# Attention and feed-forward on eight cores: the norm of o taken with positions on the partitions

## The chip, the cores and the metric

The program runs on the 8 cores of one Trainium2 chip, each with a share of the batch of its own and no traffic between cores. The metric is the device time of the slowest core in us, as the median of several executions. The profile shows one execution on its slowest core. A core's engines each work through a queue of their own, in order: TensorE (PE) multiplies matrices into the banks of PSUM, VectorE (DVE), ScalarE (ACT) and GpSimd (POOL) work element by element, SyncE (SP) issues the transfers. GpSimd reads no PSUM here: all its operands lie in SBUF.

## The reference

For each of 32 batches x is [64, 512] (64 channels, 512 positions), and so is ctx:

```
LN(x)  = (x - mean) / sqrt(var + 1e-5)                    over the 512 positions
q = softmax_over_d(Wq LN(x)) * 64^-0.5                    8 heads of d = 64
k = softmax_over_n(Wk ctx),   v = Wv ctx
o = Wo (context of k and v, applied to q) + bo            [64, 512]
x1 = x + o / max(norm of o over the 64 channels, 1e-12) * g * sqrt(64)
W  = U_top diag(relu(S_top*alpha+beta)) Vh_top + U_tail diag(S_tail) Vh_tail
     + U_r diag(S_r) diag(relu(D)) R Vh_r                 [512, 512]
y  = x1 + LN(x1) W^T + bias
```

Every core has four batches, as two pairs; a pair is one tile of 128 partitions (two batches of 64 channels) by 512 positions.

## The kernel before, in words

The order on each engine is written out by hand, in four lists of steps with numbers: TENSOR_ORDER, SCALAR_ORDER, VECTOR_ORDER, POOL_ORDER (lines 57 to 100). Each engine walks its list; a step waits for the semaphores it names and then issues its instructions. So an instruction that waits holds up all that stand behind it in its list.

There are three stages, laid over each other.

- K side, 16 units (batch, tile of two heads): k_logit (PE), k_maximum (DVE), k_exponent (ACT), k_turn (PE: eight transposes, each of 64 rows, into the two halves of ps_kt), k_copy (ACT). From these m_product (K times ctx), m_copy, g_product (times VO = Wv Wo, built once by vo_product and scaled by vo_scale on DVE) and g_normal (DVE) make G, one matrix for each pair.
- Q side, 16 units (batch, 128 positions): q_logit (PE), q_maximum, q_subtract (DVE), q_exponent (ACT), q_total, q_inverse (DVE), q_norm (POOL), q_turn (PE: four transposes of 128x128 into ps_qt), q_copy (ACT) into qT. o_all (pair 0) and o_part (pair 1, in three parts: two chunks of 128 positions, one, one) multiply G and qT into o, with 128 rows (two batches of 64 channels) and positions along the free dimension.
- The W side, which needs no input of the others: v_sum, v_centre, v_high, u_high (ACT), v_low (POOL), u_low and the rank_ steps (DVE) split the factors into two parts each; w_product0 to 15 on PE multiply them, three products each and a fourth with every fourth one; w_high and w_low split W.

The part around the change is the tail of each part n of o (n = 0: all of pair 0; n = 1, 2, 3: the parts of pair 1). o_square and o_bias (ACT, both add bo as a bias for each partition) read o from PSUM. As the norm runs over the 64 channels, which lie on partitions, square_sum (PE, line 528) sums the squares over the channels by a product with batch_of, giving one value for each position; ssq_clamp (DVE), norm_pow (POOL) take the power -1/2; norm_rows (PE, line 538) spreads it over the channels again by products with ident; o_normal (DVE) multiplies; residual (POOL for part 0, DVE for the others) adds the centred x; x1_turn (PE, line 547) transposes x1 and x1_high (ACT), x1_low (DVE) split it. x1_stats, x1_moments, x1_variance (DVE) and x1_rstd (POOL) give the second layer norm, x_bias and x1_bias (POOL) the sum x1 + bias. ffn_all and ffn_half (line 574) multiply the transposed x1 by W, y_sum (DVE) puts all together and SP writes y out.

Banks: part 0 of the tail uses ps_mo and ps_kt, parts 1 to 3 use ps_mo and the halves of ps_kt. w_product uses the two banks of the K logits (ps_kl), the last products ps_kl[1] and ps_q.

Of the kernel before, what the change touches and what calls it, by code (L numbers as in the profile page):

```python
# [51 lines left out]
def ordered(steps):  # L52
# [10 lines left out]
    m_product7 norm_rows0 q_logit7 g_product1 q_turn10 w_product0 w_product1 w_product2 w_product3 w_product4
    w_product5 w_product6 x1_turn0 q_turn11 w_product7 q_turn12 w_product8 w_product9 w_product10 w_product11
    w_product12 q_turn13 o_part1 o_part2 q_turn14 w_product13 w_product14 q_turn15 square_sum1 w_product15
    square_sum2 o_part3 norm_rows1 norm_rows2 ffn_all0 square_sum3 ffn_all1 ffn_all2 x1_turn1 x1_turn2 norm_rows3
    ffn_all3 ffn_half0 ffn_half1 x1_turn3 ffn_half2 ffn_half3 ffn_half4 ffn_half5 ffn_half6 ffn_half7
# [941 lines left out]
```

## Time and profile before

| | us |
|---|---|
| median of 3 runs | 90.95 (90.91 to 91.78) |
| the profiled execution | 90.15 |
| its span, slowest core | 88.6 (cores 87.4 to 88.6) |
| PE busy | 78.9 (89%) |
| DVE busy | 65.1 (74%) |
| ACT busy | 57.1 (64%) |
| POOL busy | 37.6 (42%) |
| granted clock of PE | full in every slice |

The span runs from the first instruction to the last; the time of an execution has some 1.5 us around it. The page's slices show PE at nine tenths or more in nearly all of the middle; DVE and ACT are that full only up to about 55 us. Transfers in are over by about 24 us. The chain of waits is 62% PE.

### The profile page before, as it was taken

How to read it: one execution, taken by the hardware profiler on the slowest of the kernel's cores; microseconds unless marked ns; L12 is line 12 of the kernel's file. 1: busy time of each engine (PE TensorE's matmuls, PEld its weight loads, DVE VectorE, ACT ScalarE, POOL GpSimd, SP SyncE). 2: the span in 40 equal slices, each digit the busy share in tenths (PEclk: the TensorE clock that was granted, in tenths of full speed). 3: DMA queues.
4: the chain of work that ended last, by engine and by line, in shares of the span. 5: the costliest groups of instructions: out<-in, count | busy, mean ns of one | idle time of the engine just before them, and what ended most of it. 6: DMA issues, size and time to landing. Idle time of an engine off the chain costs nothing.

```text
span 88.6 us, 2055 instructions; the slowest of 8 cores (87.4 to 88.6 us)
## 1 busy us (share of the span) xinstructions
PE 78.9 (89%) x577; PEld 49.4 (56%) x577; DVE 65.1 (74%) x143; ACT 57.1 (64%) x124; POOL 37.6 (42%) x46
## 2 busy tenths in 40 slices
...
DMA packets 2387, 5.68 MB, mean 64 GB/s; under 512 B 388, under 2 KB 900, under 8 KB 2120
## 3 DMA queue, kind: packets, MB, share of 16 engines
...
q8 instruction: 5, 0.08, 0.3%
q14 instruction: 6, 0.05, 0.2%
...
## 4 chain that ended last, share of the span: by engine, by line
PE 62%; issue 8%; DMA 8%; DVE 8%; ACT 5%; SPq 1%; DVEq 1%; POOL 1%; POOLq 1%; ACTq 0%
PE ps_kl L566 13%; PE ps_qt L490 8%; DMA x_pair<-first 8%; PE ps_q L473 7%; PE ps_mo L496 6%; PE ps_kl L419 6%; PE ps_kt L430 5%; PE ps_mo L445 4%; PE ps_kl L574 4%; PE ps_kt L496 2%; DVE vr_r L860 2%; ACT ekT L648 1%; PE ps_kt L528 1%; PE ps_mo L456 1%; PE ps_kl L569 1%
## 5 line engine op out<-in xcount | busy, mean ns | idle before, releaser
L344 POOL TENSOR_TENSOR qn<-eq,rec_q 128x512 f32<-128x512 f32 x16 | 16.5, 1042 | 26.4 <-DVE rec_q L788 22.2
L764 DVE TENSOR_REDUCE neg_max_k<-ps_kl 128x1 f32<-128x512 f32 x16 | 10.5, 681 | 6.0 <-PE ps_kl L419 5.6
L642 ACT ACTIVATE ek<-ps_kl,neg_max_k 128x512 f32<-128x512 f32 x16 | 11.0, 695 | 5.0 <-DVE neg_max_k L764 5.0
L667 ACT ACTIVATE qT<-ps_qt 128x512 f32<-128x512 f32 x16 | 9.6, 598 | 3.9 <-PE ps_qt L490 3.9
L430 PEld LDWEIGHTS ps_kt<-ident,ek 64*128 64x128 f32 x128 | 6.1, 138 | 8.6 <-issue 8.6
L648 ACT ACTIVATE ekT<-ps_kt 128x512 f32<-128x512 f32 x16 | 9.7, 603 | 1.9 <-PE ps_kt L430 1.6
L784 DVE TENSOR_REDUCE sum_q<-eq 128x8 f32<-128x512 f32 x16 | 10.3, 669 | 0.5 <-ACT eq L662 0.5
L419 PE MATMUL ps_kl<-c_in,wk_sb 64*128 64x512 f32 x32 | 9.5, 670 | 1.0 <-ACT ek L642 0.8
L490 PE MATMUL ps_qt<-ident,qn 128*128 128x128 f32 x64 | 10.3, 283 | 0.0
L473 PE MATMUL ps_q<-wq_sb,x_nrm 64*128 64x512 f32 x32 | 8.8, 627 | 1.0 <-ACT eq L659 0.7
L490 PEld LDWEIGHTS ps_qt<-ident,qn 128*128 128x128 f32 x64 | 7.0, 142 | 4.5 <-issue 3.9
L430 PE MATMUL ps_kt<-ident,ek 64*128 64x64 f32 x128 | 7.1, 228 | 1.2 <-ACT ek L642 0.7
L662 ACT ACTIVATE eq<-eq 128x512 f32<-128x512 f32 x12 | 7.3, 633 | 1.1 <-DVE eq L779 1.1
L779 DVE TENSOR_TENSOR eq<-ps_q,neg_max_f 128x512 f32<-128x512 f32 x12 | 7.9, 683 | 0.2 <-POOL qn L344 0.2
L445 PE MATMUL ps_mo<-ekT,ctxT 128*64 128x512 f32 x32 | 7.5, 601 | 0.5 <-ACT ekT L648 0.5
L773 DVE TENSOR_REDUCE neg_max_f<-ps_q 128x8 f32<-128x512 f32 x12 | 7.7, 669 | 0.0
L566 PE MATMUL ps_kl<-U_hi,V_hi 128*128 128x512 f32 x16 | 6.7, 417 | 0.5 <-DVE vr_r L860 0.5
L621 PE MATMUL ps_kt<-U_hi 128*128 128x512 f32 x12 | 5.0, 571 | 1.9 <-DVE U_hi L937 1.9
L372 POOL TENSOR_TENSOR rnorm<-ssq_c,minus_half 128x2 f32<-128x2 f32 (+2 forms) x4 | 4.1, 1017 | 5.8 <-DVE ssq_c L876 5.7
L566 PE MATMUL ps_kl<-U_lo,V_hi 128*128 128x512 f32 x16 | 6.3, 396 | 0.0
L566 PE MATMUL ps_kl<-U_hi,V_lo 128*128 128x512 f32 x16 | 6.3, 394 | 0.0
L350 POOL TENSOR_TENSOR V_lo<-v_sb,V_hi 128x512 fp32r<-128x512 f32 x4 | 5.9, 1496 | 0.9 <-ACT V_hi L682 0.9
...
## 6 DMA issues: line engine op xcount, KB each, us to landing
...
```

The costliest lines, as they stand in the source:

```text
L344: pool.tensor_tensor(qn[v % 2][:], eq[v % 3][:], rec_q[:, v, :].unsqueeze(2).to_broadcast([P, HEADS, DH]), ALU.mult).then_inc(q_norm, 1)
L419: last = pe.matmul(ps_kl[b][:], wk_sb[rows_of(b), at], c_in[rows_of(b), p, :], start=True, stop=True)
L430: last = pe.transpose(ps_kt[:, h, j * C:(j + 1) * C], ek[k % 4][r, j * P:(j + 1) * P], ident[r, r])
L445: last = pe.matmul(ps_mo[b * C:(b + 1) * C, :], ctxT[:, 2 * p + b, j, :], ekT[2 * p + b][:, j, :], start=(j == 0), stop=(j == CHUNKS - 1))
L473: last = pe.matmul(ps_q[b][:], x_nrm[rows_of(b), p, at], wq_sb[rows_of(b), :], start=True, stop=True)
L490: last = pe.transpose(ps_qt[:, t * P:(t + 1) * P], qn[v % 2][:, 2 * t:2 * t + 2, :], ident[:])
L566: pe.matmul(ps[:], a[:, r, i * P:(i + 1) * P], b[:, r, :], start=(r == 0 and a is V_hi and b is U_hi), stop=False)
L642: act.activation(ek[k % 4][:], ps_kl[k % 2][:], ACT.Exp, bias=neg_max_k[:, k:k + 1], accum_out=sum_k[:, b // 2, t, b % 2:b % 2 + 1]).then_ ...
L648: act.activation(ekT[b][:, :, t * P:(t + 1) * P].rearrange("p j (h i) -> p j h i", h=2), ps_kt[:, :, 0:BANK // 2].rearrange("p h (j i) -> ...
L667: act.activation(qT[b][:, :, j * P:(j + 1) * P], ps_qt[:].rearrange("p (t n) -> p t n", t=TILES), ACT.Copy).then_inc(q_sb, 1)
L764: dve.tensor_reduce(neg_max_k[:, k:k + 1], ps_kl[k % 2][:], AX.X, ALU.max, negate=True).then_inc(k_max, 1)
L784: dve.tensor_reduce(sum_q[:, v, :], eq[v % 3][:], AX.X, ALU.add).then_inc(q_sum, 1)
```

## The change

The norm, g and the residual of part n are formed with positions on the partitions and channels on the free dimension.

- ACT copies o from PSUM (o_copy), PE transposes it (o_turn), ACT squares the transposed tile (o_square), DVE sums the squares along the free dimension (ssq_total), clamps them, and POOL takes the power as before. square_sum, norm_rows and batch_of are gone.
- DVE multiplies the transposed o by g, now a row (o_gain). Part 0 is then multiplied by the power, spread over 64 columns (o_scale, DVE), and x is added on POOL (residual); for parts 1 to 3 residual is an instruction on DVE for each batch and chunk, 128x64, that multiplies and adds. It adds a transposed x that comes from memory as a new tensor, xT (512 KB, the last transfer in), not centred.
- x1 is thereby made in transposed form: x1_high and x1_low read it from SBUF, and x1_turn transposes it back, for x1_stats and x1_bias (now on DVE, out of PSUM). x_bias is gone; x1_low of part 0 goes to POOL.
- bo is added to G (g_bias on POOL, a row of bo / 8), g_bias standing between g_normal and the products.
- The centring and scaling of x is one instruction on DVE (x_normal), in the place of x_centre there and x_normal on ACT.
- vo_scale goes from DVE to ACT.
- The Q transposes 9 to 15 are eight transposes of 64 positions each into ps_kt, like the K transposes; 0 to 8 stay as they were.
- The second part of o uses ps_qt in the place of ps_kt[1].

```diff
 TENSOR_ORDER
-    k_turn14 o_all2 o_all3 q_turn8 k_turn15 q_logit6 rank_left0 square_sum0 q_turn9 m_product4 m_product5 m_product6
-    m_product7 norm_rows0 q_logit7 g_product1 q_turn10 w_product0 ...
+    o_all2 o_all3 k_turn14 q_logit6 k_turn15 q_turn8 rank_left0 m_product4 m_product5 m_product6 m_product7 q_turn9
+    o_turn0 q_logit7 q_turn10 g_product1 q_turn11 w_product0 ...
+WHOLE_TURNS = 9
...
             def q_turn(v):
+                if v == WHOLE_TURNS:
+                    pe.wait_ge(k_sb, UNITS)
                 for t in range(TILES):
-                    last = pe.transpose(ps_qt[:, t * P:(t + 1) * P], qn[v % 2][:, 2 * t:2 * t + 2, :], ident[:])
+                    if v < WHOLE_TURNS:
+                        last = pe.transpose(ps_qt[:, t * P:(t + 1) * P], qn[v % 2][:, 2 * t:2 * t + 2, :], ident[:])
+                    else:
+                        for h in range(2):
+                            r = slice(h * C, (h + 1) * C)
+                            last = pe.transpose(ps_kt[:, h, t * C:(t + 1) * C], qn[v % 2][r, 2 * t:2 * t + 2, :], ident[r, r])
...
+            def o_turn(n):
+                p, at, js = tail_part(n)
+                pe.wait_ge(o_ok[p], at + 1)
+                ps = x1_bank[n][:, turned_at(n)]
                 for i, j in enumerate(js):
-                    last = pe.matmul(ps[:, 2 * i:2 * i + 2], o_sq[p][:, j * P:(j + 1) * P], batch_of[:], start=True, stop=True)
-                last.then_inc(ssq_mm[p], 1)
+                    last = pe.transpose(ps[:, i * P:(i + 1) * P], o_sb[p][:, j * P:(j + 1) * P], ident[:])
+                last.then_inc(o_tr[p], 1)
-            def norm_rows(n):
-                for i, j in enumerate(js):
-                    for b in range(2):
-                        last = pe.matmul(ps[b * C:(b + 1) * C, i * P:(i + 1) * P], rnorm[:, p, j, b:b + 1].to_broadcast([P, C]),
-                                         ident[:], start=True, stop=True)
...
+            def o_copy(n):
+                act.wait_ge(o_mm[p], at + 1)
+                act.activation(o_sb[p][:, span(js)], o_bank[n][:, out_at(n)], ACT.Copy).then_inc(o_ok[p], 1)
             def o_square(n):
-                act.wait_ge(o_mm[p], at + 1)
-                act.activation(o_sq[p][:, span(js)], o_bank[n][:, out_at(n)], ACT.Square,
-                               bias=cols_sb[:, COL_BO:COL_BO + 1]).then_inc(sq_ok[p], 1)
+                act.wait_ge(o_tr[p], at + 1)
+                act.activation(o_sq[p][:, span(js)], x1_bank[n][:, turned_at(n)], ACT.Square).then_inc(sq_ok[p], 1)
...
+            def x_normal(p):
+                dve.wait_ge(x_rs, p + 1)
+                dve.tensor_scalar(x_nrm[:, p, :], x_pair[:, p, :], mv1[:, p, 0:1], rstd1[:, p:p + 1],
+                                  ALU.subtract, ALU.mult).then_inc(x_nrm_ok, 1)
+            def o_gain(n):
+                dve.wait_ge(sq_ok[p], at + 1)
+                dve.tensor_tensor(channels(o_g[p][:, span(js)]), channels(x1_bank[n][:, turned_at(n)]),
+                                  g_row[:].unsqueeze(1).to_broadcast([P, 2 * len(js), C]), ALU.mult).then_inc(og_ok[p], 1)
+            def ssq_total(n):
+                dve.wait_ge(sq_ok[p], at + 1)
+                dve.tensor_reduce(ssq[:, p, js[0]:js[-1] + 1, :].rearrange("p j b -> p (j b)"), channels(o_sq[p][:, span(js)]),
+                                  AX.X, ALU.add).then_inc(ssq_sum[p], 1)
             def residual(n):
-                dve.tensor_tensor(x1[p][:, span(js)], o_nrm[p][:, span(js)], x_cen[:, p, span(js)], ALU.add).then_inc(x1_ok[p], 1)
+                dve.wait_ge(og_ok[1], at + 1)
+                dve.wait_ge(rn_ok[1], at + 1)
+                for j in js:
+                    for b in range(2):
+                        cols = slice(j * P + b * C, j * P + (b + 1) * C)
+                        last = dve.scalar_tensor_tensor(out=x1T[1][:, cols], in0=o_g[1][:, cols], scalar=rnorm[:, 1, j, b:b + 1],
+                                                        in1=xT[:, 1, cols], op0=ALU.mult, op1=ALU.add)
...
+            def g_bias(p):
+                pool.wait_ge(gm_ok, p + 1)
+                pool.tensor_tensor(G, G, bo_row[:].unsqueeze(1).to_broadcast([P, 2 * TILES, C]), ALU.add).then_inc(g_sb, 1)
```

The order on PE ahead of the first W product, before:

```order
L430 MATMUL ps_kt<-ident,ek 128x64 x8
L473 MATMUL ps_q<-wq_sb,x_nrm 128x512 x2
L604 MATMUL ps_kl<-Bm_r,R_r 68x512
L528 MATMUL ps_kt<-batch_of,o_sq 128x2 x4
L490 MATMUL ps_qt<-ident,qn 128x128 x4
L445 MATMUL ps_mo<-ekT,ctxT 64x512 x8
L538 MATMUL ps_kt<-ident,rnorm 64x128 x8
L473 MATMUL ps_q<-wq_sb,x_nrm 128x512 x2
L456 MATMUL ps_mo<-VO,M_sb 64x128 x8
L490 MATMUL ps_qt<-ident,qn 128x128 x4
L566 MATMUL ps_kl<-U_hi,V_hi 128x512
```

and now:

```order
L427 MATMUL ps_kt<-ident,ek 128x64 x8
L489 MATMUL ps_qt<-ident,qn 128x128 x4
L597 MATMUL ps_kl<-Bm_r,R_r 68x512
L441 MATMUL ps_mo<-ekT,ctxT 64x512 x8
L493 MATMUL ps_kt<-ident,qn 128x64 x8
L532 MATMUL ps_qt<-ident,o_sb 128x128 x4
L469 MATMUL ps_q<-wq_sb,x_nrm 128x512 x2
L493 MATMUL ps_kt<-ident,qn 128x64 x8
L452 MATMUL ps_mo<-VO,M_sb 64x128 x8
L493 MATMUL ps_kt<-ident,qn 128x64 x8
L559 MATMUL ps_kl<-U_hi,V_hi 128x512
```

Here L528 of before is the square sums, L538 the rows of norms, L604 rank_left; of the change L493 is the Q transpose as halves and L532 o_turn. The square sums and norm rows are out, o_turn0 stands ahead of q_logit7, and one Q transpose more is ahead of the W products.

The order on DVE in the last part of the queue, before, from the clamp of part 1 on:

```order
L876 TENSOR_SCALAR ssq_c<-ps_mo 128x4
L905 BN_AGGR mv<-st 128x2
L876 TENSOR_SCALAR ssq_c<-ps_kt 128x2
L925 TENSOR_TENSOR W_lo<-ps_kl,W_hi 128x512 x2
L886 SCALAR_TENSOR_TENSOR qT<-ps_mo,g,qT 128x256
L886 SCALAR_TENSOR_TENSOR qT<-ps_kt,g,qT 128x128
L894 TENSOR_TENSOR qT<-qT,x_cen 128x256
L900 BN_STATS st<-qT 128x6 x2
L876 TENSOR_SCALAR ssq_c<-ps_kt 128x2
L894 TENSOR_TENSOR qT<-qT,x_cen 128x128
L900 BN_STATS st<-qT 128x6
L914 TENSOR_TENSOR x1T_lo<-ps_mo,x1T_hi 128x256
```

and of the change, from the sum of squares of part 1 on:

```order
L878 TENSOR_REDUCE ssq<-qT 128x4
L919 TENSOR_TENSOR x1b<-ps_qt,bias_bc 128x512
L924 BN_AGGR mv<-st 128x2
L872 TENSOR_TENSOR qT<-ps_mo,g_row 128x256
L884 TENSOR_SCALAR ssq_c<-ssq 128x4
L904 SCALAR_TENSOR_TENSOR qT<-qT,rnorm,xT 128x64 x4
L944 TENSOR_TENSOR W_lo<-ps_kl,W_hi 128x512
L928 TENSOR_SCALAR var<-mv 128x1
L878 TENSOR_REDUCE ssq<-qT 128x2
L884 TENSOR_SCALAR ssq_c<-ssq 128x2
L872 TENSOR_TENSOR qT<-ps_qt,g_row 128x128
```

There L886 was o_normal and L894 residual; now L878 is ssq_total, L872 o_gain, L904 residual (four instructions in its first part), L944 w_low3 and L919 x1_bias. What came to DVE by PE is now made on DVE from the squares.

The order on DVE around the split of W's first column block, before (L925 w_low, L773 q_maximum, L779 q_subtract, L921 w_high, L798 g_normal1):

```order
L925 TENSOR_TENSOR W_lo<-ps_kl,W_hi 128x512
L788 RECIPROCAL rec_q<-sum_q 128x8
L773 TENSOR_REDUCE neg_max_f<-ps_q 128x8 x2
L779 TENSOR_TENSOR eq<-ps_q,neg_max_f 128x512
L921 CAST W_hi<-ps_kl 128x512
L798 TENSOR_TENSOR G_sb<-ps_mo,rec_k 128x512
L779 TENSOR_TENSOR eq<-ps_q,neg_max_f 128x512
L925 TENSOR_TENSOR W_lo<-ps_kl,W_hi 128x512
```

and of the change, where o_scale stands (L944 w_low, L781 k_inverse, L762 q_maximum15, L787 g_normal1, L891 o_scale, L768 q_subtract):

```order
L944 TENSOR_TENSOR W_lo<-ps_kl,W_hi 128x512
L777 RECIPROCAL rec_q<-sum_q 128x8
L872 TENSOR_TENSOR o_g<-ps_qt,g_row 128x512
L781 RECIPROCAL rec_k<-sum_k 128x8
L762 TENSOR_REDUCE neg_max_f<-ps_q 128x8
L787 TENSOR_TENSOR G_sb<-ps_mo,rec_k 128x512
L891 TENSOR_TENSOR o_g<-o_g,rnorm 128x512
L768 TENSOR_TENSOR eq<-ps_q,neg_max_f 128x512 x2
L773 TENSOR_REDUCE sum_q<-eq 128x8 x2
```

Before, g_normal1 stood between the two subtracts; now g_normal1 and the scaling of part 0 both stand ahead of them, behind w_low0.

## Rows read from the trace of the kernel before

**Rows 1.** The page's part 1: busy us, share of the span, instructions
```profile
PE 78.9 (89%) x577; PEld 49.4 (56%) x577; DVE 65.1 (74%) x143; ACT 57.1 (64%) x124; POOL 37.6 (42%) x46
```

**Rows 2.** Windows: length, busy us of PE, PEld, DVE, ACT, POOL, clock
```profile
26.27:57.05 30.78, 30.78 (x237) 15.67 (x237) 27.27 (x54) 30.18 (x66) 15.20 (x14) 1.00 0.01 2
57.59:85.05 27.46, 27.46 (x188) 22.18 (x188) 18.87 (x47) 10.79 (x24) 16.02 (x18) 1.00 0.00 1
70.00:75.00 5.00, 5.00 (x47) 4.11 (x44) 0.31 (x2) 2.77 (x8) 3.14 (x3) 1.00 0.00 0
```

**Rows 3.** Chain of waits, 48 to 81 us: start, us, what
```profile
48.65 0.80 PE ps_kt L528 x8
...
57.14 0.45 issue
...
72.16 0.59 PE ps_qt L490 x4
...
74.14 0.44 PE ps_qt L490 x4
74.58 0.34 PE ps_mo L528 x4
...
75.97 0.12 PE ps_kt L528 x2
...
77.11 0.44 PE ps_mo L538 x8
77.55 0.24 PE ps_kt L538 x4
...
80.29 0.22 PE ps_mo L547 x2
...
80.62 0.37 PE ps_kt L538 x4
```

**Rows 4.** Timeline of PE, 53 to 55 us: start, us, instructions
```profile
53.35 1.04 PE L538 MATMUL ps_kt<-ident,rnorm 128*64 128x128 f32 x16
54.32 1.13 PE L473 MATMUL ps_q<-wq_sb,x_nrm 64*128 64x512 f32 x4
```

**Rows 5.** Chain of waits, K transposes between 27 and 31 us
```profile
27.94 0.39 PE ps_kt L430 x8
...
30.11 0.24 PE ps_kt L430 x8
```

**Rows 6.** Timeline of DVE, 45 us to the end
```profile
45.59 0.74 DVE L853 SCALAR_TENSOR_TENSOR Bm_r<-r_sb,r_tmp,Bm_r 4x512 fp32r<-4x512 f32 x1
...
55.47 1.65 DVE L860 SCALAR_TENSOR_TENSOR vr_r<-r_sb,vr_mean,vr_r 4x512 fp32r<-4x512 f32 x1
57.16 2.32 DVE L823 SCALAR_TENSOR_TENSOR U_lo<-u_sb,cols_sb,U_hi 128x512 fp32r<-128x512 f32 x2
...
67.08 0.68 DVE L925 TENSOR_TENSOR W_lo<-ps_kl,W_hi 128x512 fp32r<-128x512 f32 x1
67.67 0.69 DVE L900 BATCH_NORM_STATS2 st<-x 128x6 f32<-128x512 f32 x1
...
85.00 0.88 DVE L934 SCALAR_TENSOR_TENSOR ek<-ps_q,rstd,x1b 128x256 f32<-128x256 f32 x2 [0.49 <-PE ps_q L574]
```

**Rows 7.** Timeline of POOL, 54 to 60 us
```profile
54.88 3.39 POOL L350 TENSOR_TENSOR V_lo<-v_sb,V_hi 128x512 fp32r<-128x512 f32 x2 [0.43 <-ACT V_hi L682]
```

**Rows 8.** Groups by form: busy us, mean ns, idle before
```profile
L358 POOL TENSOR_TENSOR x<-o_nrm,x_cen 128x512 f32<-128x512 f32 x1 | 1.3, 1292 | 2.2 <-DVE o_nrm L886 2.2
...
L372 POOL TENSOR_TENSOR rnorm<-ssq_c,minus_half 128x4 f32<-128x4 f32 x1 | 1.0, 1020 | 2.2 <-DVE ssq_c L876 2.2
...
L758 DVE TENSOR_SCALAR VO<-ps_mo 64x256 f32<-64x256 f32 x2 | 0.8, 417 | 0.0
...
L886 DVE SCALAR_TENSOR_TENSOR qT<-ps_kt,g,qT 128x128 f32<-128x128 f32 x2 | 0.7, 342 | 0.0
...
L886 DVE SCALAR_TENSOR_TENSOR qT<-ps_mo,g,qT 128x256 f32<-128x256 f32 x1 | 0.5, 483 | 0.1
```

More of the change, by code:

```diff
@@ L63 @@
[L63 to L67, printed above, removed]
+    warm_up0 k_logit0 warm_up1 k_turn0 k_logit1 k_turn1 q_logit0 vo_product0 k_turn2 q_shift0 k_logit2 q_shift1
@@ L68 @@
+    w_product6 w_product7 w_product8 w_product9 w_product10 w_product11 x1_turn0 q_turn12 o_part1 q_turn13
+    w_product12 o_turn1 q_turn14 w_product13 w_product14 w_product15 q_turn15 o_part2 o_part3 o_turn2 x1_turn1
+    ffn_all0 o_turn3 ffn_all1 ffn_all2 ffn_all3 ffn_half0 x1_turn2 x1_turn3 ffn_half1 ffn_half2 ffn_half3 ffn_half4
+    ffn_half5 ffn_half6 ffn_half7
 """)
 SCALAR_ORDER = ordered("""
-    k_exponent0 k_exponent1 k_copy0 x_normal0 k_copy1 k_exponent2 k_exponent3 k_copy2 q_exponent0 q_exponent1
@@ L76 @@
-    v_high0 v_high1 q_copy9 v_sum3 v_centre2 m_copy1 v_high2 v_centre3 v_high3 u_high2 u_high3 q_exponent11
-    q_exponent12 w_high0 q_exponent13 q_copy10 q_copy11 x1_high0 q_exponent14 q_copy12 q_exponent15 q_copy13 o_bias1
-    w_high2 o_square1 o_square2 q_copy14 o_bias2 q_copy15 w_high3 o_square3 o_bias3 x1_high1 x1_high2 x1_high3
+    k_exponent0 k_exponent1 k_copy0 k_copy1 k_exponent2 k_exponent3 k_copy2 q_exponent0 q_exponent1 k_copy3
+    k_exponent4 k_exponent5 vo_scale0 vo_scale1 k_copy4 q_exponent2 q_exponent3 k_copy5 q_copy0 k_exponent6
@@ L79 @@
+    u_high3 o_square0 q_exponent12 q_exponent13 w_high0 q_exponent14 q_copy11 q_copy12 w_high2 q_exponent15 o_copy1
+    q_copy13 o_square1 x1_high0 q_copy14 q_copy15 w_high3 o_copy2 o_square2 o_copy3 o_square3 x1_high1 x1_high2
+    x1_high3
 """)
 VECTOR_ORDER = ordered("""
-    k_maximum0 k_maximum1 x_stats0 x_moments0 x_variance0 x_centre0 k_maximum2 k_maximum3 vo_scale0 vo_scale1
-    q_maximum0 q_maximum1 k_maximum4 k_maximum5 q_total0 q_total1 q_inverse0 q_maximum2 q_maximum3 k_maximum6
@@ new lines @@
+    q_maximum13 rank_split0 q_subtract12 q_subtract13 q_total11 u_low0 rank_rest0 q_inverse11 rank_split1
+    q_maximum14 u_low1 u_low2 u_low3 ssq_total0 q_total12 ssq_clamp0 w_low0 q_inverse12 o_gain0 k_inverse1
+    q_maximum15 g_normal1 o_scale0 q_subtract14 q_subtract15 q_total13 q_total14 q_inverse13 w_high1 w_low1
+    x1_stats0 q_inverse14 q_total15 w_low2 q_inverse15 ssq_total1 x1_bias0 x1_moments0 o_gain1 ssq_clamp1 residual1
+    w_low3 x1_variance0 ssq_total2 ssq_clamp2 o_gain2 x1_stats1 ssq_total3 ssq_clamp3 o_gain3 x1_low1 residual2
```

262 lines of the change are left out of this document (124 added, 138 removed).

## The prediction, as it was put on record

> **What bounds the kernel now.** I read the page's first part first. TensorE (PE) is busy 78.9 of 88.6 us, VectorE (DVE) 65.1, ScalarE (ACT) 57.1, GpSimd (POOL) 37.6 [rows 1]. A share says nothing of a stage, so the windows come next: from 26.27 to 57.05 us PE is busy for 30.78 of 30.78 us, and from 57.59 to 85.05 for 27.46 of 27.46. In the first stretch ACT and DVE are nearly full too (30.2 and 27.3); in the second DVE has 18.9 and between 70 and 75 us only 0.3 [rows 2]. So the program is one unbroken stream of matrix work, in which every us taken from PE comes off the time, as long as the other queues keep up. The chain of waits says the same: it is PE nearly throughout, with one break at 57.14, where PE stood for vr_r, the last operand of the W products [rows 3]. The span ends 3.55 us behind the last matmul of 85.05: two y sums on DVE (85.00, 0.88) and the last transfer of the output [rows 6].
>
> The profiled execution took 90.15 us with a span of 88.6; the median of the runs is 90.95. I work on the span and take the difference off the median. One per cent (0.9 us) is about what a measurement of this kernel can tell.
>
> **What PE loses and gains.**
> - Removed, the square sums: 0.80 for eight matmuls of part 0, then 0.34, 0.12 and 0.12: 1.38 us [rows 3].
> - Removed, the rows of norms: about 0.97 for part 0 (53.35 to the next group's start at 54.32) [rows 4], then 0.44, 0.24 and 0.37 [rows 3]: 2.02 us.
> - Added, o_turn: the same transposes as x1_turn, whose two of 128x128 take 0.22 [rows 3]: eight for 0.9 us.
> - Changed, the Q transposes 9 to 15: four of 128x128 take 0.59 or 0.44 [rows 3], seven such groups 3.6 us by the mean. As halves they have the form of a K transpose (eight of 64 rows each), which takes 0.39 or, behind a logit product, 0.24 [rows 5]: about 0.31, so 2.2 us, 1.4 us less (0.9 if all were 0.39, 1.9 if all were 0.24). If halves did not run in pairs the gain would be nothing, a rival below.
> Sum for PE: -1.38 - 2.02 + 0.9 - 1.4 = -3.9 us.
>
> **The front, up to 42 us.** x_normal moves from ACT to DVE, and takes there the place of x_cen, an instruction of the same size, but right behind the power on POOL: DVE now stands for that power, with k_maximum2 and 3 behind it, which ACT reads only when its first K copies are done. vo_scale (four of 0.42, 1.7 us [rows 8]) goes from DVE to ACT, behind k_exponent5. I followed both queues with the present durations: q_maximum0 comes 0.8 us earlier, then k_copy4 some 0.5 later, as ACT has the four scalings before it. When o_all0 starts, PE has done the same set of steps by about the same time. The front costs or gives 0.3 at most; I take 0. The transfer of 512 KB for xT is queued last on SP, its reader (residual0) comes 35 us later.
>
> **W products.** Ahead of the first of them PE has 0.81 + 0.97 us less of norm work and halves for q_turn9 and 10, but also o_turn0 and q_turn11: net -1.2. The wait of 0.45 for vr_r [rows 3] ends since rank_rest now stands ahead of u_low1. What is late next is the pair U_lo and V_lo of rows 2 and 3: v_high3, u_high2 and u_high3 are ACT's last steps of that stretch and end near 56.5, U_lo (two in 2.32) and V_lo (two in 3.39) then run side by side, as now [rows 6, 7]. I get 0.6 us of wait ahead of w_product2 and 3. W product 3 then ends at about 59.3 against 60.85.
>
> **The middle of the tail.** From there DVE's queue matters: w_low0 waits for ACT's w_high0, and behind it stand o_gain0, q_maximum15, g_normal1, o_scale0; then residual0 and g_bias1 follow on POOL, and o_part1 waits for g_bias1. Length: 0.6 + 0.7 + 0.7 + 0.6 + 0.6 + 0.7, and two of POOL's 1.30 (the residual's row [rows 8]) with small ones: 6.7 us behind 59.3. PE's cover is w_product4 to 11, x1_turn0 and q_turn12, 6.8 us. So nothing is lost, with a margin near zero; if DVE is late by a us here, PE is too.
>
> **The end, DVE's queue.** This is the part of the change that costs. From w_low0 (at 60.0) to the last y sum DVE has:
> - 16 instructions over 128x512, 0.68 each: 10.9 us
> - four over 256 columns, 0.42: 1.7; twelve over 128 columns, 0.29: 3.5
> - residual for parts 1 to 3 as eight scalar_tensor_tensor of 128x64. No row has that form; 128x256 takes 0.48 and 128x128 0.34 [rows 8], so 64 columns are between 0.34 (as 128) and 0.20 (what the line through the two leaves at no columns). I take 0.27, on that line: 2.2 us
> - reciprocals, clamps, moments, variances: 2.2; the y sums 1.6 (0.75, and the last two 0.88 [rows 6]).
> That is 22.1 us at full durations. Neighbours without a wait overlap: those of 128x512 at 67.08 and 67.67 start 0.59 apart while the first takes 0.68 [rows 6]. That saves 0.08 in each of the larger and some 0.05 in the smaller: 19.7. DVE will also stand still: for o_square1 (0.65), for norm_pow1 on POOL (1.02 [rows 8]), for squares of parts 2 and 3 (0.4), for rstd1 (0.6): 2.7 us. The end of the last y sum: 60.0 + 19.7 + 2.7 = 82.4. PE by itself: 85.05 - 3.9 - 0.54 + 0.6 + 0.3 (ffn_half4 for x1_low2) = 81.5, and the y sums' 0.83 behind it: 82.35. The two meet, so PE and DVE end together. Against 85.88 now: -3.5 us.
>
> At the many small ones something speaks against the change: DVE's 128x128 and 128x256 forms differ by 0.14 us, so some 0.20 of each is there whatever its size [rows 8]. The Trainium skill (VectorE: DVE Perf Modes, the TRN2 errata) says that instructions with an SBUF source pay a fixed latency each, many small tiles paying it per tile. By that rule the eight would cost 8 x 0.27 with no overlap, 0.6 us more than with it, and the sum would be -2.9, by an estimate from the rows at hand. No run here shows the eight as yet.
>
> **Rivals.**
> - **A, DVE's queue becomes the bound at the end.** The same list at full durations, 22.1, with the same 2.7 of waits: 60.0 + 24.8 = 84.8, span 87.5, -1.1 us: 89.9. With half of that lag 88.7. For it: five instructions on DVE replace three per part, and three engines must hand over o, its square, sum, power and x1 in turn. Against it: DVE is empty now from 70 to 75 us. It would show as PE waiting before the ffn products. 25% for 88.5 to 90.
> - **B, the halves of the Q transposes give nothing** (0.59 each): -3.5 + 1.4 = -2.1, 88.9. The K transposes in the same banks speak against it. 4%.
> - **C, slower: DVE and POOL block each other.** rank_rest over 4x512 took 1.65 us beside POOL's V_lo, a like form at 45.59 with POOL at rest 0.74 [rows 6, 7]: 0.91 lost. Now u_low0 to 3, rank_rest, o_scale, three x1_low and the residuals read two SBUF operands on DVE while POOL has V_lo, g_bias, norms, x1_low0. If five or more of them are hit on the path (today three are, inside the durations I used), 5 x 0.91 = 4.6 turns -3.5 into +1.1: 92.1. From four on the gain is gone. Against it: most of POOL's work in the tail is gone too (both x_bias, three x1_bias, 5.2 us), and its remaining norms wait for DVE. 5%.
> The Trainium skill (SBUF — State Buffer, two separate sides) states that DVE instructions with two SBUF inputs and GpSimd share an exclusive lock for a whole instruction. The trace agrees at that one instruction, 1.65 against 0.74.
> - **D, g_bias1 is late.** The 6.7 us above with 1.5 us of lag: o_part1 and all behind it late by as much, 89.0. For: a margin of 0.1. 8%.
>
> **Numbers.** Forecast: 90.95 - 3.5 = 87.5, 58%, its own range 86.2 to 88.5: below, no new waits (-4.4) and the better end of the halves (-0.5); above, 1 us of hand-overs that I did not see. The range for all: up to A's end, 89.8. Faster by over 1% (under 90.0): the forecast, most of A, B and D: 0.87. Within 1%: A's top and part of D and C, 0.09. Slower by over 1%: C, 0.04.
>
> **What would show it.** Right: no group with square sums or rows of norms; halves at 0.24 to 0.39; W products from about 56, PE full up to 65; last matmul near 81.3, DVE nearly full from 60 to 82. A: PE idle by 1 us or more ahead of the ffn products, releaser DVE. B: halves at 0.5 or more. C: scalar_tensor_tensor or subtracts on DVE at 1.2 us and more beside POOL. D: PE idle before o_part1, releaser POOL. The forecast falls if PE has more than 1.5 us of idle time between 26 and 81 us.

## The result

| | before | changed |
|---|---|---|
| median of 4 runs of each, on the same chip | 90.93 us (90.29 to 91.78) | 88.43 us (87.84 to 92.96) |
| ratio of the times, with 95% interval | | 0.9707 (0.965 to 0.9763) |
| the profiled execution, its span | 90.15, 88.6 | 88.03, 86.5 |
| spans of the eight cores | 87.4 to 88.6 | 85.1 to 86.5 |

Forecast were 87.5 us and 3.5 us of gain; the gain is 2.5 by the medians and 2.1 by the two spans. Repeated beside the experiments, the changed kernel came to 0.9795 (0.9746 to 0.9844), so the gain is two to three per cent. The second ratio on 90.93 us would be 89.1, above the forecast's own range (86.2 to 88.5) and inside the range for all. Disturbed executions raise several medians below, so experiments are compared by the ratio and by the median span of those cores whose clock was full: 88.3 to 88.4 us before, 86.1 changed (86.2 in the first runs).

The page of the changed kernel, part 1 (busy us, share, instructions), which answers to [rows 1]:

```profile
PE 76.9 (89%) x565; PEld 46.3 (54%) x565; DVE 68.8 (80%) x153; ACT 56.6 (65%) x126; POOL 35.2 (41%) x40
```

PE has 2.0 us less, DVE 3.7 us more. Its windows (length, busy us of PE, PEld, DVE, ACT, POOL, clock, DMA share, GB/s), cut at the first W product, at the fifth and at the end of the last matmul:

```profile
26.00:56.06 30.06, 29.94 (x241) 15.18 (x242) 29.05 (x59) 29.63 (x67) 13.08 (x13) 1.00 0.01 2
56.06:60.59 4.53, 3.56 (x13) 2.34 (x14) 4.53 (x6) 2.49 (x5) 2.13 (x2) 1.00 0.00 0
60.59:83.70 23.11, 22.71 (x168) 17.81 (x166) 18.15 (x56) 8.65 (x20) 13.45 (x13) 1.00 0.04 12
70.00:75.00 5.00, 5.00 (x43) 3.82 (x45) 2.75 (x8) 2.58 (x7) 3.98 (x4) 1.00 0.00 0
```

PE is still full up to the W products. Then it stands: 1 us of 4.5 idle, with DVE full. Between 70 and 75 us, where DVE had 0.31 [rows 2], it now has 2.75. The timeline of PE at the W products (start, us, instruction, idle before and releaser; rows between them left out):

```profile
56.06 0.47 PE L559 MATMUL ps_kl<-U_hi,V_hi 128*128 128x512 f32 x1
...
57.19 0.47 PE L559 MATMUL ps_kl<-U_hi,V_hi 128*128 128x512 f32 x1 [0.19 <-DVE U_lo L817]
...
58.89 0.48 PE L559 MATMUL ps_kl<-U_hi,V_hi 128*128 128x512 f32 x1 [0.77 <-DVE U_lo L817]
...
60.59 0.40 PE L559 MATMUL ps_kl<-U_hi,V_hi 128*128 128x512 f32 x1
```

And before, the starts of w_product0, w_product3 and w_product4:

```profile
57.59 0.47 PE L566 MATMUL ps_kl<-U_hi,V_hi 128*128 128x512 f32 x1 [0.53 <-DVE vr_r L860]
...
59.76 0.39 PE L566 MATMUL ps_kl<-U_hi,V_hi 128*128 128x512 f32 x1
...
60.69 0.40 PE L566 MATMUL ps_kl<-U_hi,V_hi 128*128 128x512 f32 x1
```

The first W product starts 1.53 us earlier than before (56.06 against 57.59). The start of w_product4 stood at 60.69 in the trace of before and is at 60.59 now: **nearly the whole gain of the first 56 us is given back in four us.** What PE waits for is this, on DVE and on POOL beside it:

```profile
53.03 0.74 DVE L854 SCALAR_TENSOR_TENSOR vr_r<-r_sb,vr_mean,vr_r 4x512 fp32r<-4x512 f32 x1
...
55.48 3.92 DVE L817 SCALAR_TENSOR_TENSOR U_lo<-u_sb,cols_sb,U_hi 128x512 fp32r<-128x512 f32 x3
55.22 2.98 POOL L358 TENSOR_TENSOR V_lo<-v_sb,V_hi 128x512 fp32r<-128x512 f32 x2
```

The three U_lo end at 59.40. In [rows 6] the last of them ended at 57.16 + 2.32 = 59.48. Over the eight cores of the two traces the first W product starts 1.8 us earlier by the medians, the last U_lo ends 0.33 earlier, w_product4 starts 0.34 earlier.

From w_product4 to the end of the last matmul the kernel before needs 24.36 us (60.69 to 85.05), the changed one 23.11 (60.59 to 83.70). By the medians of the cores the last matmul ends 1.5 us earlier (84.92 and 83.44), and 1.2 of that is won behind w_product4 (24.34 and 23.12). The timeline of PE in that stretch, Q transposes and x1_turn:

```profile
66.51 0.60 PE L540 MATMUL ps_qt<-ident,x1T 128*128 128x128 f32 x4
67.04 0.46 PE L493 MATMUL ps_kt<-ident,qn 64*128 64x64 f32 x8
67.64 1.95 PE L499 MATMUL ps_mo<-qT,G_sb 128*64 128x256 f32 x16
69.52 0.46 PE L493 MATMUL ps_kt<-ident,qn 64*128 64x64 f32 x8
69.91 0.50 PE L559 MATMUL ps_kl<-U_hi,V_hi 128*128 128x512 f32 x1
...
80.06 0.27 PE L540 MATMUL ps_qt<-ident,qT 128*128 128x128 f32 x1
80.55 0.30 PE L540 MATMUL ps_kt<-ident,qT 128*128 128x128 f32 x1 [0.22 <-DVE qT L904]
80.89 0.35 PE L567 MATMUL ps_q<-W_hi,x1T_hi 128*128 128x256 f32 x1
```

Taken from the start of each group to the start of the next: square sums 0.71 to 0, rows of norms 1.17 to 0, o_turn 0 to 0.64, x1_turn 0.88 to 1.50 (some 0.4 of it waiting, in the last rows), Q transposes 2.12 for five to 1.77 for four, the W products 9.45 to 9.23 and ffn 6.36 to 6.15. DVE near the end:

```profile
71.68 0.42 DVE L878 TENSOR_REDUCE ssq<-qT 128x4 f32<-128x256 f32 x1 [0.98 <-ACT qT L711]
...
74.83 0.88 DVE L904 SCALAR_TENSOR_TENSOR qT<-qT,rnorm,xT 128x64 f32<-128x64 f32 x4 [1.27 <-POOL rnorm L365]
...
77.06 0.28 DVE L878 TENSOR_REDUCE ssq<-qT 128x2 f32<-128x128 f32 x1 [0.64 <-ACT qT L711]
...
79.19 0.47 DVE L904 SCALAR_TENSOR_TENSOR qT<-qT,rnorm,xT 128x64 f32<-128x64 f32 x2
79.92 0.48 DVE L904 SCALAR_TENSOR_TENSOR qT<-qT,rnorm,xT 128x64 f32<-128x64 f32 x2 [0.27 <-POOL rnorm L365]
80.32 0.74 DVE L953 SCALAR_TENSOR_TENSOR ek<-ps_kl,rstd,x1b 128x512 f32<-128x512 f32 x1
...
83.45 0.87 DVE L953 SCALAR_TENSOR_TENSOR ek<-ps_q,rstd,x1b 128x256 f32<-128x256 f32 x2 [0.51 <-PE ps_q L567]
```

DVE waits four times for the hand-overs between engines (0.98, 1.27, 0.64, 0.27), and its last y sums wait 0.51 for PE. They end at 84.32, 1.56 us earlier than in [rows 6]. The span ends 2.18 us behind them, before 2.72 (by the medians of the cores 2.19 and 2.53). y_sum0 stands earlier in DVE's list, and so its transfer of 256 KB is issued at 81.15, the last two from 84.01, where before the first left at 84.59 and the last two from 85.56.

### The profile page after: what moved, and what is told of

It is laid out like the page before. It is cut to its first block, busy times and chain, and to the rows that moved or that the text cites. A ratio compares the mean times of both kernels' runs of the same rounds, so it can differ in the third digit from the quotient of the medians.

```text
span 86.5 us, 2027 instructions; the slowest of 8 cores (85.1 to 86.5 us)
## 1 busy us (share of the span) xinstructions
PE 76.9 (89%) x565; PEld 46.3 (54%) x565; DVE 68.8 (80%) x153; ACT 56.6 (65%) x126; POOL 35.2 (41%) x40
## 4 chain that ended last, share of the span: by engine, by line
PE 59%; DVE 12%; issue 9%; DMA 8%; ACT 4%; POOL 2%; SPq 1%; DVEq 1%; ACTq 0%; POOLq 0%
PE ps_kl L559 12%; DMA x_pair<-first 8%; PE ps_q L469 7%; PE ps_mo L499 6%; PE ps_kl L416 6%; PE ps_qt L489 5%; PE ps_kt L427 5%; PE ps_mo L441 4%; DVE U_lo L817 3%; PE ps_q L567 3%; PE ps_kt L493 2%; ACT VO L646 2%; DVE sum_q L773 1%; ACT ek L630 1%; PE ps_qt L499 1%
## 5 line engine op out<-in xcount | busy, mean ns | idle before, releaser
L352 POOL TENSOR_TENSOR qn<-eq,rec_q 128x512 f32<-128x512 f32 x16 | 16.6, 1042 | 23.1 <-DVE rec_q L777 20.7
L773 DVE TENSOR_REDUCE sum_q<-eq 128x8 f32<-128x512 f32 x16 | 10.7, 678 | 1.9 <-ACT eq L658 1.6
L762 DVE TENSOR_REDUCE neg_max_f<-ps_q 128x8 f32<-128x512 f32 x12 | 7.8, 672 | 0.0
L768 DVE TENSOR_TENSOR eq<-ps_q,neg_max_f 128x512 f32<-128x512 f32 x12 | 7.8, 680 | 0.0
L670 ACT ACTIVATE qT<-ps_kt 128x512 f32<-128x512 f32 x7 | 4.1, 591 | 2.9 <-PE ps_kt L493 2.9
L489 PEld LDWEIGHTS ps_qt<-ident,qn 128*128 128x128 f32 x36 | 3.8, 140 | 4.2 <-issue 4.0
L489 PE MATMUL ps_qt<-ident,qn 128*128 128x128 f32 x36 | 5.9, 286 | 0.1
```

Source lines behind the costliest of these rows:

```text
L352: pool.tensor_tensor(qn[v % 2][:], eq[v % 3][:], rec_q[:, v, :].unsqueeze(2).to_broadcast([P, HEADS, DH]), ALU.mult).then_inc(q_norm, 1)
L489: last = pe.transpose(ps_qt[:, t * P:(t + 1) * P], qn[v % 2][:, 2 * t:2 * t + 2, :], ident[:])
L762: dve.tensor_reduce(maxima[:], heads(ps_q[v % 2][:]), AX.X, ALU.max, negate=True).then_inc(q_max, 1)
L773: dve.tensor_reduce(sum_q[:, v, :], eq[v % 3][:], AX.X, ALU.add).then_inc(q_sum, 1)
```

## The experiments

Each kernel is the changed one with the edit shown, unless said otherwise.

**The changed kernel again**

> The changed kernel as it is, for the comparison with the three others on the same chip. All theories: 2.4 to 3.2% faster than the kernel before (88.4 us against 90.9).

Ratio 0.9795 (0.9746 to 0.9844), median span 86.1 against 88.4. The two intervals of the changed kernel meet at 0.975.

**The Q transposes 9 to 15 whole, in the same bank**

```diff
-                        for h in range(2):
-                            r = slice(h * C, (h + 1) * C)
-                            last = pe.transpose(ps_kt[:, h, t * C:(t + 1) * C], qn[v % 2][r, 2 * t:2 * t + 2, :], ident[r, r])
+                        last = pe.transpose(ps_kt[:, 0, t * P:(t + 1) * P], qn[v % 2][:, 2 * t:2 * t + 2, :], ident[:])
```

> Q transposes 9 to 15 as four whole 128x128 transposes again, in the same bank and in the same order, everything else as changed. The price of the prediction (halves save 1.4 us in seven steps): 1.4 us slower than the changed kernel. Theory now (from one group's start to the next, the seven steps cost 3.3 us before and 3.0 us now, halves 0.39 to 0.40 each behind anything but a logit product): 0.3 to 0.6 us slower. Rival: no difference, since the waits around them take it up.

Ratio 0.9795 (0.9752 to 0.9838), as the changed kernel beside it; median span 86.3. ACT's copy of the bank reads it whole accordingly. Timeline of PE, core 4, the dearest of the seven groups and the cheapest, each with what follows it:

```profile
66.45 0.60 PE L491 MATMUL ps_kt<-ident,qn 128*128 128x128 f32 x4
67.14 1.95 PE L497 MATMUL ps_mo<-qT,G_sb 128*64 128x256 f32 x16
...
70.52 0.63 PE L491 MATMUL ps_kt<-ident,qn 128*128 128x128 f32 x4
70.90 0.48 PE L557 MATMUL ps_kl<-U_hi,V_hi 128*128 128x512 f32 x1
```

The last group shows 0.63 us and the halves at its place show 0.46 (above), but the next group starts 0.38 later here and 0.39 later there; the first group holds up the next one by 0.69, at its place the halves by 0.60. Start to start, all seven take 3.5 us whole and 3.0 as halves: PE is spared 0.5 us, not the 1.4 of the prediction. Little of it reaches the time. The three groups ahead of the W products save 0.26, and the wait for U_lo takes it up: from the first to the fifth W product it is 4.22 us here and 4.53 in the changed kernel, by the medians of the cores. The four of the tail take 2.02 whole and 1.77 as halves, yet from w_product4 to the last matmul it is 23.1 us in both. The median spans differ by 0.2, which is within what they can tell. The rival, that the waits take it up, was right.

**V_lo of rows 2 and 3 on DVE, between the U_lo steps**

```diff
 VECTOR_ORDER
-    q_maximum14 u_low1 u_low2 u_low3 ssq_total0
+    q_maximum14 u_low1 v_low2 u_low2 v_low3 u_low3 ssq_total0
 POOL_ORDER
-    q_norm11 v_low2 v_low3 norm_pow0
+    q_norm11 norm_pow0
+            def v_low(r):
+                dve.wait_ge(v_hi_ok, r + 1)
+                dve.tensor_tensor(V_lo[:, r, :], v_sb[:, r, :], V_hi[:, r, :], ALU.subtract).then_inc(v_lo_ok[r], 1)
```

> The last two V_lo subtracts move from GpSimd to VectorE, between the U_lo ones: more work on VectorE (two of 0.6 us), none beside it on GpSimd. Theory (each of the three U_lo takes 0.74 alone and up to 1.77 us only because V_lo runs beside it on GpSimd): U_lo back to 0.74 each, fourth W product ends 0.5 to 0.7 us earlier than 60.6, the time 0.3 to 0.7 us lower than the changed kernel. Rival (U_lo is slow for another reason, or waits for its operand U_hi): U_lo stay at 1.3 us, the W products start a further 1.0 us late, the time 1 us higher.

Ratio 0.9704 (0.9654 to 0.9755), median span 85.4: 0.7 us faster than the changed kernel, with 1.4 us more work on DVE. The two intervals still overlap a little (0.9746 to 0.9755), but the traces show where it comes from: from the first to the fifth W product PE needs 3.85 us in place of 4.53, by the medians of the cores. Timeline of DVE, core 4:

```profile
54.66 0.75 DVE L821 SCALAR_TENSOR_TENSOR U_lo<-u_sb,cols_sb,U_hi 128x512 fp32r<-128x512 f32 x1
55.33 0.69 DVE L817 TENSOR_TENSOR V_lo<-v_sb,V_hi 128x512 fp32r<-128x512 f32 x1
55.94 0.74 DVE L821 SCALAR_TENSOR_TENSOR U_lo<-u_sb,cols_sb,U_hi 128x512 fp32r<-128x512 f32 x1
56.60 0.69 DVE L817 TENSOR_TENSOR V_lo<-v_sb,V_hi 128x512 fp32r<-128x512 f32 x1
57.20 0.75 DVE L821 SCALAR_TENSOR_TENSOR U_lo<-u_sb,cols_sb,U_hi 128x512 fp32r<-128x512 f32 x1
```

Five instructions take 3.3 us where three took 3.92 beside POOL: alone a U_lo takes 0.74, beside V_lo up to 1.77, and POOL's V_lo 1.28 alone and 1.49 beside. The Trainium skill (SBUF — State Buffer, two separate sides) says that a DVE instruction with two SBUF inputs and a GpSimd instruction that reads SBUF hold the shared pair of ports in turn, each for its whole length. The trace agrees: the longest U_lo, 1.77, is its own 0.74 and 1.03 more, less than the 1.28 of one V_lo.

**The same, with q_maximum14 behind the U_lo steps**

```diff
-    q_maximum14 u_low1 v_low2 u_low2 v_low3 u_low3 ssq_total0 q_total12 ssq_clamp0 w_low0
+    u_low1 v_low2 u_low2 v_low3 u_low3 ssq_total0 q_total12 ssq_clamp0 q_maximum14 w_low0
```

> As the run with V_lo 2 and 3 on VectorE, and q_maximum14, which nothing needs yet, moved from ahead of the U_lo steps to behind them. Theory (the W products' start is bound by VectorE's queue, full from 50 to 59 us in the run before): a further 0.6 us off the fourth W product's end, 0.3 to 0.6 us off the time. Rival (ScalarE's u_high3 or the transposes bind it): no change against that run, 0.7 us under the changed kernel.

87.92 us median (87.72 to 88.82), ratio 0.9664 (0.9614 to 0.9714), median span 85.3. That is 0.1 below the run above, no difference to be told, where the theory had 0.3 to 0.6. From the first W product to the fifth PE needs 3.61 us by the median of the cores, 3.85 above and 4.53 in the changed kernel. This is the fastest kernel of the case for which there is a ratio.

**The kernel BEFORE with V_lo on DVE**, the same edit on its lists

```diff
-    rank_rest0 u_low2 u_low3 o_normal0
+    rank_rest0 v_low2 u_low2 v_low3 u_low3 o_normal0
-    v_low0 v_low1 v_low2 v_low3 residual0
+    v_low0 v_low1 residual0
```

> The kernel BEFORE the change with the one edit that helped the changed one: V_lo of rows 2 and 3 on DVE between the U_lo steps, instead of POOL beside them. Theory: the mutual slowing of DVE's U_lo and POOL's V_lo costs the kernel before little, since PE there comes to w_product2 and 3 later (its wait is 0.45 us for vr_r, its w_product4 starts at 60.69): gain 0 to 0.5 us, ratio 0.995 to 1.0. Rival: it costs the kernel before the same 0.7 us, and the shortfall of the change is then not explained by it: ratio 0.992 or less.

Ratio 0.9889 (0.9844 to 0.9934), median span 87.4 against 88.3. The theory fell: the kernel before gains 0.9 us by it, as much as the changed one. It gains it at another place, by vr_r (DVE, core 4), which took 1.65 us in [rows 6]:

```profile
55.39 0.74 DVE L864 SCALAR_TENSOR_TENSOR vr_r<-r_sb,vr_mean,vr_r 4x512 fp32r<-4x512 f32 x1
```

By the medians of the cores the first W product follows the start of g_product1 by 1.43 us, before by 2.21, and from the first to the fifth W product it is 3.21 against 3.10. So the two engines' mutual slowing is no cost that the change brought. With it the change gives 88.4 - 86.1 = 2.3 us of median span, without it 87.4 - 85.4 = 2.0, the same.

**o_turn0 issued three times**, that is 8 more transposes of 128x128 on PE ahead of the W products

```diff
-                for i, j in enumerate(js):
+                for _ in range(3 if p == 0 else 1):
+                  for i, j in enumerate(js):
```

> The changed kernel with o_turn0 issued three times (the same result; 8 transposes more, 1.06 us of TensorE ahead of the W products). Theory (the 1.5 us that TensorE gained ahead of the W products is lost in the wait for U_lo): that wait takes up most of it, the fourth W product ends at 60.6 as before within 0.3, the time 0 to 0.3 us higher. Rival (TensorE bounds this stretch, as the prediction had it): 1.0 us higher.

Ratio 0.98 (0.9723 to 0.9878), median span 86.1, as the changed kernel. Timeline of PE, core 4:

```profile
52.81 1.53 PE L533 MATMUL ps_qt<-ident,o_sb 128*128 128x128 f32 x12
...
59.09 0.47 PE L560 MATMUL ps_kl<-U_hi,V_hi 128*128 128x512 f32 x1 [0.44 <-DVE U_lo L818]
```

The twelve transposes take 1.46 us from start to start, the four 0.59, so PE has 0.87 us more, not the 1.06 expected. It costs nothing: first to fifth W product is 3.75 us there, against 4.53, and from the last group of m_product to w_product4 it is 11.95 against 11.93 (medians of the cores). Just ahead of the W products PE is not the bound any more: of the 1.8 us of square sums and rows of norms that the change takes off PE there [rows 3, 4], 0.9 could have stayed.

**x1_turn0 issued three times**, the same behind the W products

> x1_turn0 on PE issued three times, of which only one is needed: 8 more transposes of 128x128, about 1.0 us, behind w_product11. Theory (PE is still the bound of the last 20 us, its queue full and DVE just beside it): the last matmul comes 0.7 to 1.0 us later and the median core span grows by 0.6 to 1.0 us, to 86.7 to 87.1. Rival A of the prediction (DVE's queue is the bound there): DVE hides most of it, span +0 to 0.3. Rival D (o_part1 waits for POOL's g_bias1): 0.14 us of it goes into the wait there, the rest is as in the theory.

Ratio 0.9862 (0.9794 to 0.993), median span 86.7: +0.6. The added transposes take 0.87 from start to start (1.40 against 0.53), and from w_product4 to the last matmul it is 23.80 against 23.12 by the medians, 0.68 more. The window of core 6, from w_product4 to the last matmul, columns as above:

```profile
59.49:83.28 23.79, 23.53 (x176) 18.47 (x174) 18.24 (x56) 8.66 (x20) 13.47 (x13) 1.00 0.04 13
```

PE has 0.26 us idle there, 0.40 in the changed kernel. So PE bounds most of the tail; the other 0.2 us went into PE's idle time there, the waits for g_bias1 and for the residuals ahead of x1_turn.

**The residuals of parts 1 to 3 twice on DVE**, the first into a tile that nobody reads

```diff
-                for j in js:
+                for dst, j in [(pad, j) for j in js] + [(x1T[1], j) for j in js]:
...
-                        last = dve.scalar_tensor_tensor(out=x1T[1][:, cols], in0=o_g[1][:, cols], scalar=rnorm[:, 1, j, b:b + 1],
+                        last = dve.scalar_tensor_tensor(out=dst[:, cols], in0=o_g[1][:, cols], scalar=rnorm[:, 1, j, b:b + 1],
```

> The residuals of parts 1 to 3 on DVE issued twice, the first time into a tile that nobody reads: eight more scalar_tensor_tensor of 128x64, about 1.7 us more on DVE, in its tail. Theory (PE is the bound, DVE has 0.5 to 1.3 us of waiting in that stretch at four places): the time grows by 0.3 to 0.9 us, as PE's idle time ahead of x1_turn2, x1_turn3 or the ffn products that need x1_low. Rival A of the prediction (DVE's queue is the bound at the end): +1.4 to 1.8 us. If DVE had real slack: 0 to 0.2.

Ratio 0.9897 (0.9843 to 0.9951), median span 87.15: +1.0, between the theory (0.3 to 0.9) and rival A (1.4 to 1.8). Timelines of DVE and of PE, core 5:

```profile
73.92 0.87 DVE L905 SCALAR_TENSOR_TENSOR pad<-qT,rnorm,xT 128x64 f32<-128x64 f32 x4 [1.27 <-POOL rnorm L366]
74.71 0.87 DVE L905 SCALAR_TENSOR_TENSOR qT<-qT,rnorm,xT 128x64 f32<-128x64 f32 x4
75.49 0.69 DVE L945 TENSOR_TENSOR W_lo<-ps_kl,W_hi 128x512 fp32r<-128x512 f32 x1
...
76.32 0.47 PE L568 MATMUL ps_kl<-W_hi,x1T_hi 128*128 128x512 f32 x1 [0.19 <-DVE W_lo L945]
...
80.68 0.30 PE L541 MATMUL ps_kt<-ident,qT 128*128 128x128 f32 x1 [0.49 <-DVE qT L905]
```

Four instructions of 128x64 take 0.79 from start to start, 0.20 each, so DVE got 1.6 us more; from w_product4 to the last matmul it is 24.06 us on this core, where the changed kernel has 23.1. DVE hides 0.6 of it and passes on 1.0, at three places on PE. **Neither queue bounds the tail alone:** 0.87 more on PE cost 0.6, 1.6 more on DVE cost 1.0.

**y_sum0 as late as the last sums**

```diff
-    residual3 y_sum0 x1_stats2 ... x1_bias3 y_sum1
+    residual3 x1_stats2 ... x1_bias3 y_sum0 y_sum1
```

> The y sum of the first pair moves to the end of VectorE's queue, just ahead of the last two, as late as before the change. Theory (before, its 256 KB were still on their way when the last ones were issued, so the span ended 2.7 us behind the last y sum; now 2.2): the time 0.4 to 0.6 us higher, the last y sum at the same moment or up to 0.3 us later, and 2.6 us or more from it to the end. Rival (the difference of 0.5 us lies in the two executions, not in the order): no difference beyond 0.1 us.

Ratio 0.9833 (0.9772 to 0.9894), median span 86.4: +0.3, just below the expectation, and the interval overlaps that of the changed kernel. The first transfer now leaves at 83.08 and the others from 83.52 (core 4). But from the last y sum to the end of the span it is 2.26 us by the median of the cores, 2.19 in the changed kernel and 2.53 before, where 2.6 or more was expected. So the order of y_sum0 does not explain the shorter end, and the +0.3 is not shown to be more than noise; what shortens the end stays open.

**The scaling of VO back on DVE**, vo_product0 staying behind q_logit0

```diff
 SCALAR_ORDER
-    k_exponent5 vo_scale0 vo_scale1 k_copy4
+    k_exponent5 k_copy4
 VECTOR_ORDER
-    k_maximum2 k_maximum3 q_maximum0
+    k_maximum2 k_maximum3 vo_scale0 vo_scale1 q_maximum0
```

> The changed kernel with the scaling of Wv Wo back on VectorE, behind k_maximum3 as before. Prediction and theory now (the front is neutral, what is gained on one queue is lost on the other): within 0.3 us of the changed kernel. Rival (it is one of the parts that bring the gain): 0.5 to 1.5 us slower.

93.53 us median, ratio 1.0123 (1.0064 to 1.0182): some 3 us slower than the changed kernel, more than either side had said. The cores whose clock stayed full, 13 of 96 in all executions, have a median span of 88.2, +2.1: so much the wait costs by itself, and what the kernel loses beyond it goes with the low clock. The window and timeline of PE, core 7:

```profile
14.00:24.00 10.00, 8.05 (x32) 3.29 (x32) 7.13 (x16) 4.24 (x10) 1.13 (x2) 0.66 0.90 285
...
15.72 0.76 PE L477 MATMUL ps_q<-neg_max_q,ident_r 128*128 128x512 f32 x1 [2.08 <-DVE neg_max_q L773]
16.41 2.08 PE L416 MATMUL ps_kl<-c_in,wk_sb 64*128 64x512 f32 x4
```

PE stands for 2.08 us and then runs with a mean granted clock of 0.66, at half speed (1.2 GHz) in the slices of core 3, where PE had before that stood 2.74 us for x_normal; the four matmuls of a K logit take 2.08 us where they take 1.13 at full clock. The Trainium skill (TensorE: Matmul & The Clock Gate, the HAM clock gate) describes such a fall behind idle time; the trace agrees in that the clock was full before the wait (1.00 from 6 to 14 us) and low behind it.

**The scaling of VO back on DVE and vo_product0 ahead of q_logit0**, as it all was

```diff
 TENSOR_ORDER
-    q_logit0 vo_product0 k_turn2
+    vo_product0 q_logit0 k_turn2
```

> The changed kernel with the scaling of VO wholly as before: on DVE behind k_maximum3, and vo_product0 ahead of q_logit0 on PE. The earlier run with the DVE part alone cost 3 us with PE's granted clock at half from about 13 to 26 us. Theory: that cost came from the combination (vo_product0 late on PE and the scaling on DVE, so that PE stood 2 us for the queries' maxima), and the move of the scaling in itself is neutral: no stretch at half clock, PE's idle time ahead of L477's neighbours under 1 us, median span of the cores within 0.4 us of the changed kernel's 86.1. Rival: x_normal on DVE and the scaling on DVE together are what DVE cannot do in time; then the stretch at half clock is there again and the time is 91 to 94 us.

91.81 us median, without a ratio; median span of the cores at full clock 86.9, +0.8, where the theory allowed 0.4. The rival was right in the main: with the scaling on DVE beside x_normal the wait and the low clock are there whatever the order on PE. But the order has a share: with vo_product0 late, as above, PE waits 2.08 us and the span at full clock is 88.2, with it early 1.57 at most and 86.9. Timelines of DVE and PE, core 5:

```profile
11.81 0.55 DVE L748 TENSOR_SCALAR x_nrm<-x_pair,mv,rstd 128x512 f32<-128x512 f32 x1 [0.82 <-POOL rstd L345]
12.27 1.28 DVE L764 TENSOR_REDUCE neg_max_k<-ps_kl 128x1 f32<-128x512 f32 x2
13.47 0.86 DVE L758 TENSOR_SCALAR VO<-ps_mo 64x256 f32<-64x256 f32 x2
14.37 0.88 DVE L758 TENSOR_SCALAR VO<-ps_qt 64x256 f32<-64x256 f32 x2
15.27 1.29 DVE L773 TENSOR_REDUCE neg_max_q<-ps_q 128x8 fp32r<-128x512 f32 x2
...
16.11 0.45 PE L477 MATMUL ps_q<-neg_max_q,ident_r 128*128 128x512 f32 x1 [1.57 <-DVE neg_max_q L773]
16.49 1.82 PE L416 MATMUL ps_kl<-c_in,wk_sb 64*128 64x512 f32 x4
```

With x_normal on DVE, which waits 0.82 for POOL's power, the four scalings come on top, 1.8 us from 13.47 to 15.27, and only then the maxima of Q. On core 3, behind the same idle time of 1.57 us, the clock stayed full; on core 5 it was 0.60 of full from 16 to 20 us and 0.55 from 20 to 24.

**x1_turn3 one product later**, on top of the fastest

```diff
-    ffn_half0 x1_turn2 x1_turn3 ffn_half1
+    ffn_half0 x1_turn2 ffn_half1 x1_turn3
```

> As the run with q_maximum14 moved, and x1_turn3 one ffn product later on TensorE, where it stood and waited 0.2 to 0.4 us for the last residual. Theory (TensorE ends the chain): 0.1 to 0.3 us off that run, some 1.5 us under the changed kernel in all. Rival (VectorE's last steps, which wait for x1_turn3, end the chain): no change or 0.2 us more.

Median span 85.3, as without it; there is no ratio (lowest time 87.56). PE's wait is not gone, it is 0.41 us for DVE's x1T_lo one product later. The rival was right.

## Why the prediction came out as it did, point by point

- **Direction and mechanism: right.** The square sums and rows of norms are gone from PE, DVE carries their work, PE stays the main bound.
- **The front neutral: right, and not for free.** o_all0 starts at 42.35 us, before at 42.2. The prediction took x_normal's and vo_scale's moves as two small ones. They hang together: DVE can wait for POOL's power only because the scaling left it. With the scaling back on DVE it is +0.8 us where the clock stays full and 2.5 to 3.4 us on the cores where it falls (88.6 and 89.5 at mean clocks of 0.98 and 0.96). That x_normal on DVE is what makes the scaling too much for it is argued from the queue; no run puts x_normal back.
- **Start of the W products: right**, 56.06 against about 56 forecast, in part by errors that cancelled. PE's terms over the whole program were, start to start: square sums 1.52 and not 1.38, rows 2.14 and not 2.02, o_turn 1.23 and not 0.9, and the halves gave far less. And the net of -1.2 ahead of the W products does not follow from its own items, which come to -1.4: -1.8 for the norm, -0.4 for two turns, +0.45 for o_turn0, +0.3 for q_turn11.
- **The wait for U_lo and V_lo: the size failed.** 0.6 us forecast, 1.4 measured (4.53 us for the stretch in place of 3.10). The prediction added the last ACT steps and the pairs of [rows 6, 7]. The chain that holds w_product3 was in the trace of before whole: its last U_lo ended at 59.48, right ahead of w_product3's start at 59.76. Now three U_lo take 3.92 us beside V_lo, where vr_r and two U_lo had taken 4.0, and the last ends at 59.40. PE came 1.5 us earlier to a door that opened at the same time.
- **The halves of the Q transposes: the size failed**, and for the time rival B, put at 4%, was what happened, with 0 to 0.2 us in place of 1.4. The price of the seven whole groups was about right for the new order, 3.6 forecast and 3.5 measured. The halves were priced at 0.31 each from pieces of the chain of waits [rows 5]; start to start they cost 0.34 to 0.60, 3.0 in all and not 2.2. In the order of before, the seven whole groups took about 3.1 start to start (0.35 to 0.56 each, the wait for vr_r left out), so against the kernel before the term is worth 0.1.
- **The middle of the tail: right.** From w_product4 to where g_bias1 lets o_part1 go it is 67.5 - 60.6 = 6.9 us, forecast 6.7 against a cover of 6.8; PE waits 0.14 (67.50 to 67.64). Rival D is there with a tenth of its lag.
- **The end: PE and DVE meet, right; the place is 2 us later.** Last matmul 83.70, forecast 81.5; last y sum 84.32, forecast 82.4. Of PE's 2.2 us, 1.3 are the halves, 0.8 the wait for U_lo, 0.3 o_turn and 0.3 the dearer x1_turn (0.62 more, where 0.3 of waiting was forecast); the square sums and rows give 0.3 back, the W products, o_part and ffn another 0.3. DVE's queue was sized well: from w_low0 to the last y sum it takes 22.7 us, forecast 22.4. It starts late, at 61.61 and not 60.0, as w_low0 waits for W_hi. That 60.0 rests on an end of w_product3 at 59.3, and the prediction's own terms give 59.8 (60.85 - 1.2 - 0.45 + 0.6). The eight small instructions of the residual cost 0.20 to 0.24 each, where 0.27 less some overlap was forecast. The estimate by the Trainium skill (VectorE: DVE Perf Modes, the TRN2 errata), 0.6 us dearer, is not borne out here.
- **Not forecast:** the end behind the last y sum is 0.54 us shorter in the two traces read, 0.34 by the medians of the cores, which gave back a part. The reason stays open, as the run with y_sum0 late shows.
- **Rival A** (DVE bounds the end) is half true: DVE passes on 1.0 of 1.6 us, yet PE passes on 0.6 of 0.87. **Rival C** has its mechanism, 0.7 to 0.9 us, but in both kernels; the price of it in the change is nil. vr_r even lost its 0.9: 0.74 now against 1.65.
- The test set down for a fall of the forecast, more than 1.5 us idle on PE between 26 and 81 us, gives 1.48, most of it (0.97) in the wait for U_lo: just at its edge, as the result is. That the first measurement, 88.43, lies inside the forecast's own range (up to 88.5) is in part luck.

What stays open, beside the shorter end: whether an earlier U_hi on ACT would open the rest of the wait. In the fastest kernel w_product3 still waits 0.29 us for the last U_lo. On core 4 that one starts at 58.30, right behind a V_lo on a full DVE, while ACT's last U_hi ended at 57.54, so DVE's queue is the likelier bound; u_high2 ahead of v_high3 was not tried.
